# A gated attention and FP4 feed-forward block on one core: from two slot tables in a loop to one static program of ticks

**Profiler page.** How to read it: one execution, slowest core, us unless ns; L and a number is a source line. 1 busy time by engine, 2 the same in 40 slices (tenths; PEclk the granted TensorE clock), 3 DMA queues, 4 the chain that set the end, 5 groups by cost and what they waited for, 6 DMA issues and landing times.

```text
span 1022.2 us, 16297 instructions
## 1 busy us (share of the span) xinstructions
PE 888.5 (87%) x5072; PEld 489.7 (48%) x5072; DVE 632.5 (62%) x1224; ACT 652.5 (64%) x1180; POOL 515.5 (50%) x586
## 2 busy tenths in 40 slices
PE   0261779999999999999999999899999999999997
PEld 0141556555554555455555555454555555543433
DVE  6779988476547675476547775476547775472111
ACT  1320687598628983598628983598628982778193
POOL 2822666356545665356545675357445575522111
PEclk9867999999999999999999999999999999999999
DMA  4041111111112110211112110111012110100000
GB/s 134 31 93 31 32 31 33 52 32 31 33 32 73 32 32 9 68 32 31 32 32 73 32 32 20 56 32 32 32 32 73 32 32 21 32 1 1 31 11 21
DMA packets 27009, 38.38 MB, mean 38 GB/s; under 512 B 4456, under 2 KB 14312, under 8 KB 26792
## 3 DMA queue, kind: packets, MB, share of 16 engines
q1 hardware_dynamic: 26920, 37.26, 12.6%
HBM read 28.76 MB, written 8.49 MB: 36 GB/s over the span
## 4 chain that ended last, share of the span: by engine, by line
PE 42%; issue 20%; POOL 18%; ACT 9%; DVE 9%; POOLq 0%; DMA 0%; SPq 0%; ACTq 0%; DVEq 0%
PE conv L537 12%; POOL pair_lo L343 8%; POOL pair L335 4%; PE up L563 3%; ACT up L689 3%; PE gate L563 3%; PE gate L593 3%; PE gate L592 3%; PE gate L591 3%; PE up L565 3%; PE gate L565 3%; ACT gate L689 2%; PE up L593 2%; PE up L592 2%; PE up L591 2%
## 5 line engine op out<-in xcount | busy, mean ns | idle before, releaser
L537 PE MATMUL conv<-pair_hi,t_in 128*128 128x288 f16 x1280 | 236.0, 292 | 40.9 <-DVE z L868 29.9
L777 POOL TENSOR_TENSOR h<-h 128x512 f16<-128x512 f32 (+1 forms) x99 | 103.9, 1050 | 266.6 <-ACT h L695 266.6
L689 ACT ACTIVATE gate<-gate,step_scale 128x512 f32<-128x512 f32 (+1 forms) x297 | 189.1, 637 | 33.9 <-PE gate L565 32.6
L860 DVE TENSOR_TENSOR z<-conv,q_cols 128x512 f32<-128x512 f32 x128 | 88.3, 690 | 196.6 <-PE conv L537 191.1
L874 DVE TENSOR_REDUCE o_cols<-z 128x128 f32<-128x1280 f32 x128 | 190.2, 1486 | 4.4
L689 ACT ACTIVATE up<-up,step_scale 128x512 f32<-128x512 f32 (+1 forms) x297 | 189.1, 637 | 0.5 <-PE up L565 0.4
L537 PEld LDWEIGHTS conv<-pair_hi,t_in 128*128 128x128 f16 x1280 | 125.1, 100 | 102.0 <-DVE z L868 38.8
L343 POOL TENSOR_TENSOR pair_lo<-pair,pair_hi 128x1152 f16<-128x1152 f32 x64 | 151.7, 2387 | 28.8 <-ACT pair_hi L658 28.8
L563 PE MATMUL gate<-xn_cols,w_gu 128*128 128x512 f16 (+1 forms) x396 | 143.9, 363 | 21.7 <-ACT gate L689 21.0
L335 POOL TENSOR_TENSOR pair<-c_cols 128x1024 f32<-128x1024 f32 x64 | 144.9, 2265 | 35.2 <-ACT c_cols L642 35.2
L563 PE MATMUL up<-xn_cols,w_gu 128*128 128x512 f16 (+1 forms) x396 | 144.5, 365 | 18.3 <-ACT up L689 9.4
(11 more groups left out here) (120 smaller groups left out, 1313.9 us busy)
## 6 DMA issues: line engine op xcount, KB each, us to landing
c_in<-ctx SPq DMA_DIRECT2D x64, 128.0 KB
x_in<-x SPq DMA_DIRECT2D x64, 128.0 KB
t_in<-toeplitz_taps SPq DMA_DIRECT2D x32, 256.0 KB, 3.2
out<-x SPq DMA_DIRECT2D x64, 128.0 KB
packed_gu<-gu_packed SPq DMA_DIRECT2D x1, 1408.0 KB, 8.1
h<-dn_rows SPq DMA_DIRECT2D x4, 320.0 KB, 6.3
square<-dn_packed SPq DMA_DIRECT2D x1, 384.0 KB, 8.6
h<-dn_rows SPq DMA_DIRECT2D x1, 256.0 KB, 8.2
```

Source lines behind the costliest of these rows:

```text
L537: mm = pe.matmul(conv_bank[:, half, 0:PAIRS], w, m[:, q % 2, 2 * b + half, :], start=(b == 0 and part == 0 and m is pair_hi), stop=(b == n ...
L689: act.activation(bank, bank, ACT.Copy, scale=step_scale[:, k, up * IC + u:up * IC + u + 1]).then_inc(step_scaled, 1)
L777: pool.tensor_tensor(h[:, 1, u, cols], h32[:, u % 2, cols], h[:, 0, u, cols], ALU.subtract).then_inc(h_lo, 1)
L860: dve.tensor_tensor(spread(first[:, :, 0:HALF], 2 * (HALF + 8), 4), spread(y, HALF, 4), spread(ql, 0, 4), ALU.mult).then_inc(z_filled, 1)
```

**Old kernel.**

| what | before |
|---|---|
| median of 3 runs | 1023.88 us (1023.87 to 1027.13) |
| the profiled execution: its own time, its span | 1024.03 us, 1022.2 us |
| busy PE / ACT / DVE / POOL | 888.5 / 652.5 / 632.5 / 515.5 us |
| mean granted TensorE clock | 0.969 of full speed |
| chain that ended last, by engine | PE 42%, issue 20%, POOL 18%, ACT 9%, DVE 9% |

**Task.**

```python
def xattn(k, v, q, ssm_kernel, D, head_dim):     # k = v = ctx, q = layernorm(x); (B, 256, 512)
    kv = einsum('bhil,bhjl->bijhl', k_, v_)      # 8 x 8 products per head
    y = irfft(rfft(kv, 2 * L) * rfft(ssm_kernel, 2 * L))[..., :L]   # causal convolution along L
    out = y + kv * D
    return einsum('bijhl,bhil->bjhl', out, q_)
def ffn(x, ...):                                 # FP4 weights, a scale per 128 inputs; inner size 1408
    gate, up = split(x @ w_gu.T)
    y = (silu(gate) * up) @ w_down.T
    return y / sqrt(mean(y * y) + EPS)
x = x + tanh(g_xattn) * xattn(ctx, ctx, layernorm(x), ssm_kernel, D, 8)
x = x + tanh(g_ffn) * ffn(layernorm(x), ...)
```

**Modification.** One table of ticks, written out for the whole program, replaces the slots and the loop. A gate or up tile starts every 4 ticks and makes its four steps 3 ticks apart, in a ring of three PSUM banks. A group's down products run one chunk at a time, spread over the ticks of the next group's gate and up, in a bank of their own (`y_sum`). The groups are now 2, 2, then seven times 4 heads. The opening is written out by hand: two heads, with the gate and up weights unpacked in six batches between their stages; a gate step of the first group waits only for its own batch, and the down weights are unpacked in ticks 40, 56 and 72. The cross-partition maximum of the weight scales goes through two TensorE transposes in place of two POOL reductions. For the first four heads the sum over the weighed products is nine f32 TensorE products with the identity (`gather`) and an ACT copy, in place of the DVE reduction. h overwrites silu_g, the scaled ctx overwrites its input (the host reverses ctx blocks), x1 has nine slots, and the odd groups' h uses the room of the packed weights.

```diff
+SIZES = [2, 2] + [QUAD] * ((HEADS - QUAD) // QUAD)
+EARLY = 4
+BANKS = 3
+TILE_TICKS = 4
+STEP_TICKS = 3
+GROUP_TICKS = GU * TILE_TICKS
+STEPS = {TILE_TICKS * at + 1 + STEP_TICKS * k: (at // GU, at % GU, k) for at in range(TILES) for k in range(LB)}
...
+    _tick = TILE_TICKS * (2 * _at + 1) + 1 + STEP_TICKS * (LB - 1)
+    place(_tick, "make_h", _at // IC, _at % IC)
+    place(_tick + 1, "h_high", _at // IC, _at % IC)
+    place(_tick + 2, "h_low", _at // IC, _at % IC)
+HEAD_TICKS = GROUP_TICKS // QUAD
+WINDOW = [(0, "add_attention", -1), (0, "load_taps", 1), (0, "conv", 0, 0, 0), (1, "weigh", 0, 0), (3, "sum", 0, 0), (2, "scale_c", 1),
...
+        if _own < EARLY and _stage == "sum":
+            _stage = "gather"
...
+DOWN_CHUNKS = [0, 1, 2, 3, 5, 6, 7, 7, 10, 11, 11]
+SQUARE_AT, MEAN_AT, FINISH_AT = 12, 13, 16
...
+    place_down(GROUP_TICKS * (_g + 1) + 8 + HEAD_TICKS * _i, _n, DOWN_CHUNKS, SQUARE_AT, MEAN_AT, FINISH_AT)
+for _i in range(QUAD):
+    place_down(GROUP_TICKS * GROUPS + 8 + IC * _i, HEADS - QUAD + _i, range(IC), IC, IC + 1, IC + 2)
-GATE_BATCHES = [(0, 3), (3, 3), (6, 3), (9, 2)]
+GATE_BATCHES = [(0, 2), (2, 2), (4, 2), (6, 2), (8, 2), (10, 1)]
+DOWN_AT = {40: 0, 56: 1, 72: 2}
...
-        pair_bank = [[ps("gate0", [P, ROWS]), ps("up0", [P, ROWS])], [ps("gate1", [P, ROWS]), ps("up1", [P, ROWS])]]
-        y_bank = [pair_bank[1][0], pair_bank[1][1], pair_bank[0][1], pair_bank[1][0]]
+        sums = ps("gate_up", [P, BANKS, ROWS])
+        y_sum = ps("y_sum", [P, L])
+        conv_banks = [ps("conv", [P, 2, 512]), sums[:, 0:2]]
...
+            def gather(head, n):
+                m = head * LB + n
+                wait(pe, o_ready, m)
+                pe.wait_ge(z_filled, (m + 1) * 3)
+                terms = [(s, w) for s in range(SLOTS_Z) for w in range(2) if (s, w) != (SLOTS_Z - 1, 1)]
+                for at, (s, w) in enumerate(terms):
+                    mm = pe.matmul(y_sum[:, n * P:n * P + P], ident[:, :], z[:, n % 2, :, s * HALF:s * HALF + HALF, w],
+                                   start=(at == 0), stop=(at == len(terms) - 1))
+                mm.then_inc(gathered, 1)
...
-                    if isinstance(grp.n, int) and grp.n == 0:
-                        pe.wait_ge(w_scaled, len(GATE_BATCHES) + 2 * len(DOWN_BATCHES) + 4)
+                    if g == 0 and tile % 2 == 0:
+                        pe.wait_ge(w_scaled, 1 + [first <= tile // 2 < first + count
+                                                  for first, count in GATE_BATCHES].index(True))
+                    if at >= BANKS:
+                        pe.wait_ge(h_ready if (at - BANKS) % 2 else silu_done, (at - BANKS) // 2 + 1)
...
+            for tick in range(LAST_TICK):
+                step = STEPS.get(tick)
+                if step:
+                    gate_up_step(*step)
+                for stage, *what in TICKS.get(tick, []):
+                    if stage == "conv":
+                        conv(*what)
...
+                    elif stage == "down":
+                        down(*what)
...
-            pool.partition_all_reduce(col(PEAK_W), col(MAX_W), P, RMAX).then_inc(w_peak, 1)
-            pool.partition_all_reduce(col(PEAK_D), col(MAX_D), P, RMAX).then_inc(w_peak, 1)
...
+            gate_weights(0)
+            dve.wait_ge(z_zeroed, 1)
+            weigh(0, 0)
...
+            gate_weights(3)
+            add_attention(1)
...
+            gate_weights(4)
+            x_low(1)
+            stats(3)
+            gate_weights(5)
+            split_scales()
+            for tick in range(LAST_TICK):
```

More of the change, by code:

```diff
@@ L115 @@
[L115 to L118, removed]
-GATE_BATCHES = [(0, 3), (3, 3), (6, 3), (9, 2)]
-DOWN_BATCHES = [(0, 2), (2, 2), (4, 2)]
[L123 to L130, removed]
+SIZES = [2, 2] + [QUAD] * ((HEADS - QUAD) // QUAD)
+GROUPS = len(SIZES)
+FIRST_HEAD = [sum(SIZES[:g]) for g in range(GROUPS + 1)]
@@ new lines, with place @@
+GROUP_OF = [g for g in range(GROUPS) for _ in range(SIZES[g])]
+X1_SLOTS = 9
+EARLY = 4
+BANKS = 3
+TILE_TICKS = 4
+STEP_TICKS = 3
+TILES = GROUPS * GU
+GROUP_TICKS = GU * TILE_TICKS
+STEPS = {TILE_TICKS * at + 1 + STEP_TICKS * k: (at // GU, at % GU, k) for at in range(TILES) for k in range(LB)}
+SCALED = {}
+for _tick in sorted(STEPS):
+    if STEPS[_tick][2] < LB - 1:
+        SCALED[STEPS[_tick]] = len(SCALED) + 1
+TICKS = {}
+def place(tick, stage, *what):
+    TICKS.setdefault(int(tick), []).append((stage,) + what)
@@ new lines, with place_down @@
+for _n in range(2, HEADS + 1):
+    _wide = WINDOWS[_n + 1] - WINDOWS[_n] if _n < HEADS else HEAD_TICKS
+    for _at, _stage, _shift, *_rest in WINDOW:
+        _own = _n + _shift
+        if _own < EARLY and _stage == "sum":
+            _stage = "gather"
+        if _own < HEADS and (_shift >= 0 or _n > 2):
+            place(WINDOWS[_n] + _at * _wide // HEAD_TICKS, _stage, _own, *_rest)
+DOWN_CHUNKS = [0, 1, 2, 3, 5, 6, 7, 7, 10, 11, 11]
+SQUARE_AT, MEAN_AT, FINISH_AT = 12, 13, 16
+def place_down(tick, head, chunks, square, mean, finish):
+    for c in range(IC):
+        place(tick + chunks[c], "down", head, c)
+    place(tick + square, "square_y", head)
+    place(tick + mean, "y_scalars", head)
+    place(tick + finish, "finish", head)
@@ L133, in gate_words @@
+DOWN_AT = {40: 0, 56: 1, 72: 2}
+for _tick, _batch in DOWN_AT.items():
+    place(_tick, "unpack_down", _batch)
+place(0, "store_scales")
+place(8, "spread_scales")
+DOWN_STEPS = 2 * len(DOWN_BATCHES) + 4
 def gate_words(batch):
@@ L136, in gate_words, with columns @@
     return LB * first * 2 * P // 4, LB * count * 2 * P // 4
[L139 to L180, removed]
+def columns(g):
+    first = FIRST_HEAD[g] % QUAD
+    return slice(first * P, (first + SIZES[g]) * P)
 def wait(eng, sem, count):
@@ L359, in feeds, with rows_of, load_x @@
[L359 to L366, removed]
-        block = es.enter_context(nc.Block())
+        block = es.enter_context(nc.Block())
+        def rows_of(tensor, head, half):
+            return tensor[8 * half:8 * half + 8, head * HD:head * HD + HD, :].rearrange("b i l -> i b l")
+        def load_x(eng, head):
+            wait(eng, x1_ready, head - 3)
+            for half in range(2):
+                eng.dma_start(x_in[64 * half:64 * half + 64, head % 4, :],
+                              rows_of(x, head, half)).then_inc(x_loaded[head % 4], 16)
@@ new lines, in load_taps, with load_factors @@
+            def load_taps(head):
+                wait(sp, conv_done, (head - 1) * LB)
+                first = toeplitz[head:head + 1, 0, 1:1 + L]
+                windows = bass.AP(tensor=first.tensor, offset=first.offset, ap=[[1, P], [P + L, 2], [1, L]])
+                sp.dma_start(t_in[:, head % 2, :, :], windows).then_inc(t_loaded[head % 2], 16)
+            def load_factors():
+                first = tap_scale[0:HEADS, 0:1]
+                everywhere = bass.AP(tensor=first.tensor, offset=first.offset, ap=[[0, P], [1, HEADS]])
+                sp.dma_start(tap_factor[:, :], everywhere).then_inc(factor_loaded, 16)
@@ new lines, in turn_x, with conv @@
+            def turn_x(head):
+                wait(pe, q_cols_ready, turned["q"] * 2)
+                wait(pe, xn_lo, turned["x"])
+                pe.wait_ge(xn_rows_ready, head + 1)
+                turn(turn_b, xn_rows[:, :].rearrange("p (b t) -> p b t", b=LB), xn_turned)
+                turned["x"] += 1
+            def conv(head, n, b):
+                if b == 0:
+                    wait(pe, z_filled, (head * LB + n - (head < 2)) * 3)
+                    if n == 0:
+                        pe.wait_ge(t_loaded[head % 2], (head // 2 + 1) * 16)
+                    if n % 2 == 0:
+                        pe.wait_ge(pairs_lo, head * 2 + n // 2 + 1)
+                for part, moving in ((0, (pair_hi, pair_lo)), (1, (pair_hi,))):
+                    w = t_in[:, head % 2, part, (n - b) * P:(n - b + 1) * P]
+                    for m in moving:
+                        for half in range(2):
+                            mm = pe.matmul(conv_home(head, n)[:, half, 0:PAIRS], w, m[:, head % 2, 2 * b + half, :],
+                                           start=(b == 0 and part == 0 and m is pair_hi),
+                                           stop=(b == n and part == 1))
+                if b == n:
+                    mm.then_inc(conv_done, 1)
@@ L572, in gate_up_step @@
                     mm.then_inc(gate_done, 1)
-            def down(grp, s, part):
-                f = grp.n * IC
-                place = grp.tiles().index(s)
-                if part == 0:
-                    if place == 0:
-                        pe.wait_ge(silu_done, f + IC - 1)
-                    elif place == 1:
-                        pe.wait_ge(h_ready, f + IC - 1)
-                    elif place == 2:
-                        pe.wait_ge(h_ready, f + IC)
-                    else:
-                        pe.wait_ge(out_ready, grp.head(s) - 2)
-                for c in DOWN_PARTS[part]:
```

(309 more changed lines are left out.)

754 lines of the change are left out of this document (277 added, 477 removed).

**After the run.** The kernel now needs 3.2% less time.

| what | before | after |
|---|---|---|
| median | 1025.4 us (4 runs) | 992.16 us (991.16 to 994.47, 4 runs) |
| ratio to before, 95% interval | 1 | 0.968 (0.965 to 0.971) |
| span of the profiled execution | 1022.2 us | 991.1 us |
| busy PE / ACT / DVE / POOL | 888.5 / 652.5 / 632.5 / 515.5 us | 891.5 / 670.3 / 618.7 / 513.1 us |
| first gate matmul starts at | 116.8 us | 73.7 us |

The kernel became 3.2% faster: inside the forecast range, short of the forecast 965 us.

A forecast was written before the change was run, and what follows sets the result against it. The prediction took TensorE to bound the kernel, busy 888.5 of 1022.2 us. From 1024 us it took 17 for the opening and 42 for the steady groups, giving 965 us, between 932 and 1000.

The forecast's parts named there:

- TensorE bounds it; a steady group loses 6 us: Steady group of four heads: TensorE busy 111.5 of 117 us; 3 idle and about 3 stalled busy us go.
- Six us over seven groups, -42 us: Steady part: three tiles in flight and down products filling gaps save 6 us in each of seven groups, -42 us.
- First gate step about 45 us earlier: Opening: first gate step at about 80 us, 45 earlier, with fewer weights, two heads and no POOL reductions ahead.
- The row at 124.9 us: Opening: the old profile's row taken as the first gate step, behind DVE's unpacking and the POOL reductions.
- Of that 28 us is handed back, net -17 us: Opening: later convolutions take back some 17 us and 72 gather products 11 us, leaving about -17 us.
- No gain in the tail: Tail: 8 idle us of its last 50; a last group of four ends with a bare down product, no gain.

**Why the prediction was right in direction and range, and short of its time.**

**The main cause.** The kernel became 31 to 33 us faster (spans, medians) mainly because the gate and up steps wait less for ACT's rescaling. Steps of a tile stand three ticks apart in a ring of three banks, and the down products stand between them, not behind them. A full group with the same matmuls fell from a mean of 113.9 us to 108.4 us; in one group of each the weight loads waited 12.0 us for the rescaling before and 5.4 us after. Undoing either half alone loses more than the gain. With the steps one tick apart a group took about 131 us and the kernel 1227.4 us; in one such group the weight loads waited 35.6 us for the rescaling. With a head's down products in one block a group took about 117 us and the kernel 1059.2 us; but in the group looked at about half of the loss is another wait, of the transposes for DVE's sum (4.9 us, not 0.5), which the spread products fill as well. Writing out the loop of the old kernel, with its order kept, gave 1018.5 us: some 6 us of the gain need no new order. Its groups at full granted clock took 112.2 us, so the new order is worth 3.8 us a group at the same clock. No run undid the three banks or the bank of the down products alone.

**"TensorE bounds it; a steady group loses 6 us": right.** It lost 5.5 us: 1.8 us of idle time, where 3 had been forecast, and 3.7 us of time that the profile counts as busy, where 3 had been forecast. Not all of it is waiting: the old groups' granted clock was 0.97 to 1.00, the new ones' 1.00, and the two old groups at 1.00 took 112.0 and 113.4 us. The same 613 or so matmuls of a full group are "busy" for 104.2, 106.1, 108.0 and 116.6 us in the changed kernel, with down in a block, in the old kernel and with close steps (the last at a granted clock of 0.95). The weight loads' own busy time stays at 59 to 60 us, so a busy TensorE hides waits of its weight loads. The Trainium skill (Trainium Kernel Development and Optimization, "Performance Expectations") calls matmul busy time a bad metric for how close a kernel is to roofline, because matmuls are pipelined, and weight loads' busy share a good one. The traces agree: the changed kernel's group of 108.4 us and the one of 132.5 us with close steps have TensorE busy for 96% and 88%, and weight loads busy for 56% and 45%.

**"Six us over seven groups, -42 us": mis-sized.** Only four groups after the change are full ones with full down products beside them. At equal work (each kernel read when its matmuls, at one price for each form, add up to the same amount) the steady part gained 25.6 us.

**"First gate step about 45 us earlier": right in size,** 43.1 us (116.8 to 73.7). The row at 124.9 us was not the first step, only the first one on the chain: a chain shows who was on the path, not when a stage began.

**"Of that 28 us is handed back, net -17 us": the step that failed.** The forecast let 17 us of later convolutions and 11 us of identity products come off the early start, and no waiting. At equal work the changed kernel led by 26 us after 10 us of work, by 3 us after 60, and was 6 us behind after 200: nothing of the early start was left.

- The identity products that sum heads 2 and 3 on TensorE lie on the path of the first small group: with those two heads summed on DVE it took 77.9 us, not 86.3, and the kernel 986.0 us. They cost 0.23 us each at full clock, 16 us for the 72, where 0.15 us each had been taken from the busy time of a transpose.
- Fewer convolutions come later than forecast. 180 of their products ran before the old first step and 126 before the new one: 54 products, 0.9 heads, about 7 us at their spacing of 0.1225 us, not 1.5 heads and 17 us.
- An early start is not worth its full price: held back by 27.8 us until all weights were unpacked, the kernel lost 17.7 us. The first small group then took 74.7 us, not 86.3, and DVE, which had unpacked the down weights before it, was busy for 29.9 us of it, not 53.5.
- The rest is waiting, which the forecast had at nothing, and it was not isolated. In the two small groups TensorE sits idle for 19 and 12 of 86 us, and its waits there end mostly on DVE's weighing and summing of the heads (10.4 us ahead of the identity products alone). That these groups are simply short of matmuls to put between a head's stages is argued, not shown.

**"No gain in the tail": wrong by 12 us.** The forecast counted only the 8 idle us of the last 50, and let a bare down product of the last group eat them up. The old kernel ended with a group of two heads whose gate and up steps stood alone; ACT is busy 32 of its last 50 us, and the busy time of TensorE hides waits there too. The new one ends with a group of four beside the down products of the group before; TensorE is busy 98.8 of the last 109.3 us. Over the last 102 us of work the weight loads waited 36.0 us for the rescaling in the old kernel and 15.0 us in the new one. This is read from the traces; no run changed the sizes alone.

The sum at equal work: 6 us lost in the opening, 26 gained in the steady groups, 12 at the end, 31 in all; the forecast had been 17 + 42 + 0. That the time lies inside the range is in part luck: without the 12 us at the end, which the forecast had at nothing, the kernel would have taken about 1004 us (an estimate: 992 + 12), outside it.

**What to carry to other kernels.**

When an accumulation must go through another engine between its steps, put work that needs nothing from that engine between the steps, a little at a time, and keep several tiles in flight; a block of the same work elsewhere is worth far less. The same small pieces fill other waits too, so look at where each of them stands. Price an earlier start by following it to the end at equal work: what it leaves undone, what then falls into the first stages and what they wait for can take all of it back. Compare stages by the time that the same instructions take from start to start, not by the busy time of TensorE.

**What the runs showed of the hardware.**

An f32 product of 128 by 128 with the identity shows as two matmul records and takes twice a transpose of that size: nine took 2.04 us back to back, four transposes 0.44 us. The chain of the changed kernel has both (start, us, what). The nine at 25.22 us took 3.73 us; convolution products just ahead of them are slow too (0.24 us each at 20 us, 0.12 at 42 us), though the profile shows a granted clock of 1.00 there, and why was not settled:

```profile
25.22 3.73 PE y_sum L469 x18
...
31.16 0.44 PE turn_b L438 x4
31.59 2.04 PE y_sum L469 x18
```

The same DVE instruction on 128x512 words took 2.59 us beside a POOL operation and 0.42 us later, without one; it ended 0.28 us after POOL's. From the timeline of the changed kernel (start, us, engine, line):

```profile
16.78 2.55 POOL L785 TENSOR_TENSOR pair_lo<-pair,pair_hi 128x1152 f16<-128x1152 f32 x1
...
17.02 2.59 DVE L1016 TENSOR_SCALAR h_even<-packed_gu 128x512 int32<-128x512 int32 x1
```

```profile
40.92 0.42 DVE L1016 TENSOR_SCALAR h_even<-packed_gu 128x512 int32<-128x512 int32 x1
```

The Trainium skill has a rule that fits (SBUF — State Buffer, "Who interferes with whom"): GpSimd and a VectorE instruction in a 2-port mode share a pair of ports as an exclusive lock; the one that issues first holds it for its whole instruction, and the other is blocked. These rows agree: POOL started first, by 0.24 us, and DVE ended right behind it.
